# Two-layer dense attention with adjacency: last tile of each layer moved by band copies inside SBUF instead of TensorE transposes

### What is the reference?

```python
def _layer(x, cooccur, wq, bq, wk, bk, wv, bv, scale):
    q = x @ wq.T + bq
    k = x @ wk.T + bk
    v = x @ wv.T + bv
    att = jax.nn.softmax(jnp.einsum('ac,bc->ab', q, k) * scale, axis=-1)
    att = att + cooccur
    return jax.nn.relu(att @ v)

scale = 1.0 / math.sqrt(D_H)                       # D_H = 256
h = _layer(x, adj, wq0, bq0, wk0, bk0, wv0, bv0, scale) + (x @ wres.T + bres)
h = _layer(h, adj, wq1, bq1, wk1, bk1, wv1, bv1, scale) + h
out = _layernorm(x + h)                            # x: 2048 x 256, adj: 2048 x 2048, float32
```

### What does the change do?

Three things change. First, the last tile of each layer (15 and 31) takes `copy_own` and `turn_tile` as all others do, but its strips go from `mix` to `bands` directly by 12 transfers inside SBUF (`spread_last`), not through the scratch; TensorE's 16 transposes per layer, ScalarE's ordering of the adjacency and VectorE's four copies from PSUM go. Second, at the border between the layers and at the end, ScalarE keeps two high parts, copies its strips, and keeps two more; the queries of layer two are kept after the first high parts of the last group; VectorE's turn of tile 29 moves behind the row maximum of tile 31, and that of tile 31 behind `normalize(28)`. Third, at the start the first queries are kept ahead of the second part of `x`, and the split of the third part moves behind that of the value weights.

```diff
+            def spread_last(n):
+
+                sp.wait_ge(tile_turned, (n - SLOTS + 1) * GROUP)
+                for i in range(CHUNKS):
+                    sp.wait_ge(combined, n * CHUNKS + i + 1)
+                    for b in range(BANDS):
+                        if b != i:
+                            sp.dma_start(band(bands, i)[:, n % SLOTS, b], band(mix, b)[:, n % SLOTS, i * BANK:(i + 1) * BANK])\
+                                .then_inc(last_banded, DMA)
...
-                if by_copies(n):
+                if by_scratch(n):
                     spread(n)
-                    sp.wait_ge(own_copied, COPIED[n] * BANDS)
                 else:
-                    sp.wait_ge(adj_ordered, n // TILES + 1)
+                    spread_last(n)
+                    sp.wait_ge(last_banded, DMA * BANDS * (BANDS - 1) * (n // TILES + 1))
+                sp.wait_ge(own_copied, (n + 1) * BANDS)
...
+            keep_q(0, second_pair)
             split_x(1)
-            split_x(2)
-            keep_q(0, second_pair)
             keep_row_const(0)
             split_wv(0)
+            split_x(2)
             split_bv()
...
             quarter(TILES - 1)
-            order_adj(TILES - 1)
             split_x1(0)
             softmax(TILES - 1)
-            quarter(TILES)
+            j0 = BLOCKS * (GROUPS - 1) - QUARTER
+            keep_hi(j0)
+            keep_hi(j0 + 1)
+            copy_own(TILES - 1)
+            keep_hi(j0 + 2)
+            keep_hi(j0 + 3)
             split_x1(1)
-            keep_q(GROUPS, first_pair)
             j0 = BLOCKS * (GROUPS - 1)
             keep_hi(j0)
             keep_hi(j0 + 1)
+            keep_q(GROUPS, first_pair)
...
-                if n == ALL - 1:
-                    order_adj(n)
                 softmax(n)
                 keep_rest(n - 2)
-            act.wait_ge(combined, ALL * CHUNKS)
-            quarters_of(ALL - 3)
+
+            j0 = ENTRIES + (TILES - 3) * QUARTER
+            keep_hi(j0)
+            keep_hi(j0 + 1)
+            copy_own(ALL - 1)
+            keep_hi(j0 + 2)
+            keep_hi(j0 + 3)
...
             def turn_tile(n):
                 gg, k = n // GROUP, n % GROUP
-                if by_copies(n):
-                    dve.wait_ge(own_copied, COPIED[n] * BANDS)
-                    dve.wait_ge(banded[n % SLOTS], DMA * BAND_LOADS * COPIED_OF_SLOT[n])
+                dve.wait_ge(own_copied, (n + 1) * BANDS)
+                if by_scratch(n):
+                    dve.wait_ge(banded[n % SLOTS], DMA * BAND_LOADS * BOUNCED_OF_SLOT[n])
+                else:
+                    dve.wait_ge(last_banded, DMA * BANDS * (BANDS - 1) * (n // TILES + 1))
...
-                if n < ALL - 1:
-                    turn_tile(n - 2)
+                turn_tile(n - 2)
                 finish(n)
...
+            keep_q(0, second_pair)
             split_x(1)
-            keep_q(0, second_pair)
             split_wv(0)
...
             keep_z(GROUPS - 2)
+            split_x1(1)
             turn_tile(TILES - 1)
-            split_x1(1)
-            keep_q(GROUPS, first_pair)
             j0 = BLOCKS * (GROUPS - 1)
             keep_lo(j0 + 1)
+            keep_q(GROUPS, first_pair)
...
-            for n in range(TILES + GROUP, ALL - 1):
+            for n in range(TILES + GROUP, ALL):
                 rows_tile(n)
-            turn_tile(ALL - 3)
-            rows_tile(ALL - 1)
             turn_tile(ALL - 2)
             normalize(ALL - 5)
-            turn_tile(ALL - 1)
             for n in range(ALL - ROWS_LAG - 1, ALL):
+                if n == ALL - 3:
+                    turn_tile(ALL - 1)
                 keep_rows(n)
                 normalize(n)
...
-            turn_last(TILES - 1)
             queries(GROUPS, first_pair)
...
-            turn_last(ALL - 1)
             turn_rest(ALL - 2)
             turn_rest(ALL - 1)
```

More of the change, by code:

```diff
@@ L59, with by_scratch @@
 LO_BY_DVE = [sum(by_dve(k) for k in range(jj + 1)) for jj in range(LAYERS * ENTRIES)]
-def by_copies(n):
+def by_scratch(n):
     return n % TILES != TILES - 1
-COPIED = [sum(by_copies(k) for k in range(n + 1)) for n in range(ALL)]
-COPIED_OF_SLOT = [sum(by_copies(k) for k in range(n % SLOTS, n + 1, SLOTS)) for n in range(ALL)]
+BOUNCED = [sum(by_scratch(k) for k in range(n + 1)) for n in range(ALL)]
+BOUNCED_OF_SLOT = [sum(by_scratch(k) for k in range(n % SLOTS, n + 1, SLOTS)) for n in range(ALL)]
 LO_BY_POOL = [jj + 1 - LO_BY_DVE[jj] for jj in range(LAYERS * ENTRIES)]
@@ L182, in two_layer_attention @@
         x_first_loaded, x_rest_loaded = sem("x_first_loaded"), sem("x_rest_loaded")
-        adj_ordered = sem("adj_ordered")
         adj_loaded = [sem(f"adj_loaded{i}") for i in range(SLOTS)]
         bounced = [sem(f"bounced{i}") for i in range(CHUNKS)]
-        own_copied = sem("own_copied")
+        own_copied, last_banded = sem("own_copied"), sem("last_banded")
         banded = [sem(f"banded{i}") for i in range(SLOTS)]
@@ L203, in two_layer_attention @@
         exped, inverted, combined = sem("exped"), sem("inverted"), sem("combined")
-        tile_turned, last_turned, mix_hi, mixed = sem("tile_turned"), sem("last_turned"), sem("mix_hi"), sem("mixed")
+        tile_turned, mix_hi, mixed = sem("tile_turned"), sem("mix_hi"), sem("mixed")
         pool_lo, dve_lo, rows_kept = sem("pool_lo"), sem("dve_lo"), sem("rows_kept")
@@ L255, in spread @@
                 for i in range(CHUNKS):
-                    sp.wait_ge(bounced[i], len(others(i)) * DMA * COPIED[n])
+                    sp.wait_ge(bounced[i], len(others(i)) * DMA * BOUNCED[n])
                     for at in others(i):
@@ L455, in softmax @@
                     act.wait_ge(combined, n * CHUNKS)
[L456 to L459, removed]
+                nc.scalar.activation(probs_by_tile, scores, ACT.Exp, bias=exp_bias[:, n % 2:n % 2 + 1], scale=1.0,
                                      accum_out=row_sum[:, n % 2:n % 2 + 1]).then_inc(exped, 1)
@@ L472, in quarter @@
             def quarter(t):
-                if t < TILES:
-                    copy_own(t - 1)
+                copy_own(t - 1)
                 for k in range(QUARTER):
@@ L489, in keep_rest @@
                 nc.scalar.activation(rows_of(n)[:, n % GROUP], rest_ps(n), ACT.Copy).then_inc(rest_kept, 1)
[L491 to L497, removed]
             act.dma_start(ident[:], ident_in).then_inc(ident_loaded, DMA)
@@ L709, in combine @@
                 dve.wait_ge(inverted, n + 1)
[L710 to L717, removed]
                 dve.wait_ge(adj_loaded[n % SLOTS], BANDS * DMA * (n // SLOTS + 1))
@@ L743, in turn_tile @@
                         dve.wait_ge(dve_lo, LO_BY_DVE[last_read])
[L744 to L748, removed]
                 for q in range(GROUP):
@@ L1063, in make_rows @@
                     ins.then_inc(mixed, 1)
[L1065 to L1073, removed]
             def tile(t):
```

### Where does the old version spend its time?

How to read it: one execution, slowest core, us unless ns; L and a number is a source line. 1 busy time by engine, 2 the same in 40 slices (tenths; PEclk the granted TensorE clock), 3 DMA queues, 4 the chain that set the end, 5 groups by cost and what they waited for, 6 DMA issues and landing times.

```text
span 449.8 us, 7121 instructions
## 1 busy us (share of the span) xinstructions
PE 437.9 (97%) x2452; PEld 381.8 (85%) x2452; DVE 343.4 (76%) x622; ACT 260.8 (58%) x416; POOL 183.8 (41%) x172
## 2 busy tenths in 40 slices
PE   8999999999999999998999999999999999999995
PEld 7788887888888888886789889999899989999995
DVE  3667998877688678899754798788788878889853
ACT  4565566667354765692523667565666656666540
POOL 1200003253144444464973004555365407444585
PEclk9999999999999999999999999999999999999999
DMA  8938988888789788986031688889878887888211
GB/s 251 256 85 235 256 235 233 235 232 235 197 226 232 211 226 227 243 244 140 1 94 47 180 246 248 249 224 246 232 214 237 237 228 202 236 239 234 91 25 47
DMA packets 46467, 89.42 MB, mean 199 GB/s; under 512 B 9180, under 2 KB 19296, under 8 KB 42336
## 3 DMA queue, kind: packets, MB, share of 16 engines
q1 hardware_dynamic: 45712, 88.84, 72.5%
q10 hardware_dynamic: 656, 0.14, 0.1%
q0 software_dynamic: 64, 0.00, 0.0%
HBM read 63.25 MB, written 25.69 MB: 198 GB/s over the span
## 4 chain that ended last, share of the span: by engine, by line
PE 77%; DVE 12%; ACT 3%; issue 2%; POOL 2%; DMA 2%; SPq 1%; POOLq 0%; DVEq 0%; ACTq 0%
PE psum L1011 34%; PE psum L1031 17%; PE psum L1060 16%; PE psum L988 4%; PE psum L978 4%; DVE chunk_max L691 3%; DVE turned L750 3%; DMA turned<-x_columns 2%; DVE mix L721 2%; POOL ring L325 2%; ACT probs L459 2%; PE psum L992 1%; DVE q_hl L678 1%; PE psum L1043 1%; DVE turned L747 1%
## 5 line engine op out<-in xcount | busy, mean ns | idle before, releaser
L325 POOL TENSOR_TENSOR ring<-turned,ring 128x512 fp32r<-128x512 f32 x120 | 155.9, 1331 | 237.7 <-ACT ring L450 237.7
L1011 PE MATMUL psum<-x_hl,q_hl 128*128 128x512 f32 x768 | 181.1, 391 | 2.4 <-ACT probs L459 1.3
L1011 PEld LDWEIGHTS psum<-x_hl,q_hl 128*128 128x128 f32 x768 | 142.5, 188 | 32.6 <-issue 3.9
L459 ACT ACTIVATE probs<-psum,exp_bias 128x2048 f32<-128x2048 f32 x32 | 63.1, 1971 | 93.3 <-DVE exp_bias L701 93.2
L691 DVE TENSOR_REDUCE chunk_max<-psum 128x1 f32<-128x512 f32 x128 | 83.3, 683 | 23.5 <-PE psum L1011 23.1
L1060 PE MATMUL psum<-v_hl,ring 128*128 128x256 f32 x768 | 95.9, 284 | 0.9 <-POOL ring L325 0.9
L1060 PEld LDWEIGHTS psum<-v_hl,ring 128*128 128x128 f32 x768 | 93.1, 191 | 1.4 <-POOL ring L325 1.3
L1031 PE MATMUL psum<-ring,v_hl 128*128 128x512 f32 x384 | 90.1, 391 | 1.6 <-ACT ring L450 1.4
L1031 PEld LDWEIGHTS psum<-ring,v_hl 128*128 128x128 f32 x384 | 71.6, 188 | 18.0 <-issue 1.8
L468 ACT ACTIVATE bands<-mix 32x512 f32<-32x512 f32 x120 | 75.5, 629 | 18.9 <-DVE mix L721 16.5
L721 DVE SCALAR_TENSOR_TENSOR mix<-probs,inv_sum,mix 128x512 f32<-128x512 f32 x120 | 82.2, 748 | 1.1
(11 more groups left out here) (78 smaller groups left out, 239.9 us busy)
## 6 DMA issues: line engine op xcount, KB each, us to landing
mix<-adj SPq DMA_DIRECT2D x128, 256.0 KB, 5.3
band_scratch<-mix SPq DMA_DIRECT2D x60, 192.0 KB, 3.5
bands<-band_scratch SPq DMA_DIRECT2D x60, 192.0 KB, 2.9
band_scratch<-mix SPq DMA_DIRECT2D x60, 128.0 KB, 3.3
bands<-band_scratch SPq DMA_DIRECT2D x60, 128.0 KB, 2.7
band_scratch<-mix SPq DMA_DIRECT2D x60, 64.0 KB, 3.0
bands<-band_scratch SPq DMA_DIRECT2D x60, 64.0 KB, 2.7
y<-x_columns SPq DMA_DIRECT2D x8, 256.0 KB, 3.3
```

Source lines behind the costliest of these rows:

```text
L325: pool.tensor_tensor(ring_block(jj, 1), turned_block(jj), ring_block(jj, 0).bitcast(F32), ALU.subtract).then_inc(pool_lo, 1)
L459: nc.scalar.activation(to, of, ACT.Exp, bias=exp_bias[:, n % 2:n % 2 + 1], scale=1.0, accum_out=row_sum[:, n % 2:n % 2 + 1]).then_inc(expe ...
L1011: ins = nc.tensor.matmul(psum[:, c, :], q_hl[:, gg % 2, a, jc, t * P:(t + 1) * P], x_hl[:, b, jc, c * BANK:(c + 1) * BANK], start=(i == 0 ...
```

### What were the times without the change?

| what | value |
|---|---|
| median of 3 runs | 453.03 us (452.12 to 453.2) |
| the profiled execution, its own time | 451.58 us |
| its span | 449.8 us |
| TensorE busy | 437.9 us, 97% |
| VectorE busy | 343.4 us, 76% |
| ScalarE busy | 260.8 us, 58% |
| GpSimd busy | 183.8 us, 41% |

### Did it help?

The edit hardly moved the run time (+0.25%).

The changed kernel took 453.66 us (median; 451.89 to 454.93) against 452.53 us for the kernel before in the same set of runs. The ratio is 1.0025, 95% interval 1.0014 to 1.0037: slower by 1.1 us, where a gain of 3.4 us had been forecast. The profiled execution took 453.62 us with a span of 451.8 us, 2.0 us more than the span before.

The account below looks back on a forecast made before the run. TensorE, busy for 97% of the span, was taken to bound the kernel. End 2.2, border 0.7 and start 0.5 us sum to 3.4 us off, 453.0 to 449.6 us; range 447.8 to 452.2 us.

Parts of the forecast that it names:

- start: Before the first values: the 0.78 us wait for the first queries goes, the values' bias gives part back; 0.5 us off.
- border: Between the layers: 1.91 us of transposes and a 1.39 us wait go, tighter order; block 48 near 212.3 us, 0.7 off.
- end: After tile 31's scores: 2.2 us off, 1.5 from tile 29's product starting earlier, the rest from a wait for GpSimd.
- The rival named in the forecast: At the border, transfers queue behind tile 16's adjacency, land 6 us late, unhidden; end near 455.5 us; slower given 0.07.

### Why was the prediction wrong?

The forecast was 3.4 us faster (start 0.5, border 0.7, end 2.2); the kernel became 1.1 us slower. The main cause is the new order of ScalarE's work at the border between the layers, which makes TensorE wait longer than the removed transposes had taken: from the scores of tile 15 to the last four blocks of layer one it was 43.89 us before and 45.03 us after. Put into the kernel before by itself, the border's part made it 1.4 us slower and the start's part 0.9 us slower; the end's part made it 1.1 us faster. With ScalarE's order at the border alone mended, transfers and all, that stretch took 42.77 us, and the changed kernel 451.54 us, 1.2 us less than the kernel before.

Layer one's product with the values goes by 64 blocks, 16 for each group of four tiles. For a block, ScalarE puts the high part of the turned attention into a ring of four entries, and GpSimd or VectorE makes the low part from it; high part 46 is that of block 46. Block 48 is the first that needs tile 15.

- **The border was forecast as a gain of 0.7 us; this step failed in sign, with 1.1 us lost.** That TensorE's 1.9 us of transposes and a wait of 1.4 us would go was read rightly, and that high parts 46 and 47 would be held back behind the copies of tile 15's strips was seen, but not summed. TensorE waited 1.57 us for high part 46, so the chain behind it (block 47, keeping the sum of the third group, its split, then VectorE's turn of tile 15) started later, and block 48 began 22.71 us after the scores of tile 15, against 22.83 before: 0.1 us was left of the saving.
- **The forecast stopped at block 48, and the next blocks lost 1.3 us more.** ScalarE now keeps the queries (1.25 us) and a split (1.05 us) between high parts 49 and 50. Before, the queries stood ahead of high part 48, where ScalarE has time: it idled 5.19 us there in the changed kernel. High part 50 came at 217.61 us, 3.15 us after high part 48, and TensorE waited 1.10 us for the low part that follows from it. With high parts 46 and 47 put ahead of the strips and the queries ahead of high part 48 again, block 48 began 21.16 us after the scores of tile 15, and the one wait left in the blocks behind it was 0.39 us, for the low part of block 51.
- **The start was forecast as a gain of 0.5 us; this step failed in sign too, by an amount that is less certain.** The wait of 0.78 us for the first queries did go, and the first scores started at 17.25 instead of 18.09 us. But the bias of the values, which by the forecast comes no earlier, came later: ScalarE's split of the third part of x moved, GpSimd's share of that split moved with it, and it ran beside VectorE's short steps for the bias. One of them took 1.50 us instead of 0.47. The first values started at 21.61 instead of 20.91 us. Part of that 0.70 us is the luck of the one profile before: two kernels with its start unchanged, timed with the border's part and the end's part alone, had their first values at 21.37 and 21.51 us. When ScalarE split the bias first and GpSimd also waited until VectorE had made it, the steps took 0.47 and 0.74 us, and the kernel 452.59 us. That run shows the collision itself; of its 1.1 us the trace shows 0.4 at the start, because TensorE then waited 1.16 us for GpSimd's split. Moving the bias ahead in ScalarE's list, without moving GpSimd, had gained nothing (453.57 us).
- **The end was right in kind and too large.** 2.2 us were forecast, 1.5 from an earlier product of tile 29 and the rest from a wait for GpSimd; 1.55 us came in the trace. The product of tile 29 began 11.79 us after the scores of tile 31 instead of 13.66, which is 1.87 us, and the wait for GpSimd shrank from 0.92 to 0.21 us. What the sum lacked is a new wait: GpSimd's early low parts now run beside VectorE's combine, which took 4.82 us instead of 2.74; the strips, and the third and fourth high part behind them, wait for it, and TensorE waits 0.62 us.
- **The rival named in the forecast, transfers that land 6 us late at the border, did not happen** (its time, 449.6 and 6 us, makes 455.6 and not 455.5 us). They landed by 212.34 us, when SyncE went on to load the next adjacency; VectorE came to the turn at 213.72 us. Counted from the scores of tile 15 that is 19.8 us at most, as in the forecast (210 us, with those scores at 190.15 us). At the end, too, they stayed off the path, as forecast: VectorE came to the turn of tile 31 with no idle time before it.

The two steps of VectorE that collide are of the kinds named in the Trainium skill, page "SBUF — State Buffer", section "Who interferes with whom": a VectorE instruction with two SBUF inputs contends with a GpSimd instruction that reads SBUF, and `tensor_scalar` can take the shared port pair as well, if its operands meet the conditions of the two-port mode. The traces agree: combine took 2.74 us alone and 4.82 us beside GpSimd, the `tensor_scalar` step 0.47 and 1.50 us.

What stays open: read from the profiled pair without the fall of the clock, the differences sum to +0.4 us, and the times to +1.1 us. In that pair the clock was 0.72 from 69 to 75 us after and 1.00 before, worth 1.6 us. Four of the eight kernels profiled had such a fall there, among them one whose start was that of before. Over the runs the mean granted clock was 0.994 for the changed kernel and 0.997 for the kernel before (58 runs, timed beside the experiments). It was 0.998 or more in 1 of the 22 runs of the changed kernel and in 28 of those 58; the kernel before took 452.2 us (median) in these 28 and 453.1 us in the other 30. So a lower clock in more of the runs can make up much of the rest. Why the changed kernel meets it more often is not shown.

### What carries over to other kernels?

When a step leaves the busiest engine, follow what is now queued in front of the operands of its next work: here a copy that waits, placed between two high parts, and queries placed between two others cost 2.3 us together, more than the 1.9 us of 16 transposes. Carry the sum on past the point where the engine starts again, through the blocks that follow: here the third of them waited. And when work moves on one engine, move with it in thought whatever it releases on GpSimd, and look which VectorE steps then run beside it.

### What was not expected of the hardware?

A `tensor_scalar` over two partitions and 512 columns took 1.50 us beside a GpSimd subtraction that runs over 128 partitions, and 0.47 us alone. Transfers of 64 KB inside SBUF landed 2.0 us after issue (median), sooner than the 2.7 us of the same size from the scratch, but each took 0.59 us of SyncE's queue (median), against 0.42 us for those from the scratch.
